# Four mixture-of-experts layers on one core: the phases of neighbouring scan pairs interleaved in the block loops

### What does this kernel compute?

```python
ek = jnp.exp(jnp.minimum(k, 30.0)); ekv = ek * v
def step(carry, x):
    a, b = carry
    ekv_t, ek_t = x
    a = a * decay + ekv_t
    b = b * decay + ek_t
    return ((a, b), (a, b))
_, (nf, df) = lax.scan(step, init, (ekv_t, ek_t))
_, (nb, db) = lax.scan(step, init, (ekv_t, ek_t), reverse=True)
num = nf + nb - ekv + euk * v
den = df + db - ek + euk
cond = sigmoid(r) * (num / jnp.maximum(den, 1e-08)) * (0.8 + 0.2 * tf)   # r is x
...
# per layer: logits, top k of E experts, softmax gates, act(t @ w1) @ w2, weighted sum
x = x + _L0_ffn_ref(_L0_cond_ref(x, side, side, ...), ...)   # E=16, top 4
x = x + _L1_ffn_ref(_L1_cond_ref(x, side, side, ...), ...)   # E=8, top 2
x = x + _L2_ffn_ref(_L2_cond_ref(x, side, side, ...), ...)   # E=16, top 2, one shared
x = x + _L3_ffn_ref(_L3_cond_ref(x, side, side, ...), ...)   # E=8, top 2, one shared
```

### Which lines change?

The order of the phases becomes pair p's 0 to 2, then pair p - 1's 7 and 8, then pair p's 3 to 6. The number of phases per block and the first block change with it, and ScalarE weighs a scan one block later than VectorE is given it. The order of the two loops over pairs in ScalarE's block also changes: all weighing, then all staging.

```diff
+def phase_order():
+
+    out = [(0, k) for k in range(7)]
+    for p in range(1, PAIRS_PER_LAYER):
+        out += [(p, k) for k in (0, 1, 2)] + [(p - 1, k) for k in (7, 8)] + [(p, k) for k in (3, 4, 5, 6)]
+    return out + [(PAIRS_PER_LAYER - 1, k) for k in (7, 8)]
+
+
 def pair_steps(l):

-    first = (2, 1, 1)[l]
-    per_step = (0.85, 1.75, 1.3)[l]
-    return {(p, k): first + int((p * PHASES + k) / per_step) for p in range(PAIRS_PER_LAYER) for k in range(PHASES)}
+    first = (2, 1, 3)[l]
+    per_step = (0.82, 1.55, 1.25)[l]
+    return {pk: first + int(n / per_step) for n, pk in enumerate(phase_order())}
...
                     for p in range(PAIRS_PER_LAYER):
-                        if r == made[p, 1]:
-                            weigh(Pair(l + 1, p), 0)
-                        if r == made[p, 2]:
-                            weigh(Pair(l + 1, p), 1)
+                        for i in range(2):
+                            if r == min(made[p, 1 + i] + 1, ly.nb + 2):
+                                weigh(Pair(l + 1, p), i)
+                    for p in range(PAIRS_PER_LAYER):
                         if r == min(made[p, PHASES - 1] + 1, ly.nb + 2):
                             stage(Pair(l + 1, p))
```

### What did one profiled run look like?

One profiled execution on the slowest core, in us unless ns is written; L12 is line 12 of the kernel. 1 busy time (PEld: TensorE's weight loads), 2 busy tenths in 40 slices (PEclk: granted clock), 3 DMA queues, 4 the chain that ended last, 5 costly groups with the idle time before them and its releaser, 6 DMA issues.

```text
span 788.7 us, 10868 instructions
## 1 busy us (share of the span) xinstructions
PE 643.6 (82%) x2684; PEld 391.3 (50%) x2705; DVE 407.2 (52%) x832; ACT 299.1 (38%) x780; POOL 358.8 (45%) x282
## 2 busy tenths in 40 slices
PE   0033669999999985889997987889999999999991
PEld 0032335656666642455555544555555656656660
DVE  6996937676777335567825455557044111212221
ACT  3324534555555431344435434445334222222220
POOL 4200136878877503267750416778504103444332
PEclk9999879999999998899999989999989999999996
DMA  7991664656655463588755457777495101323216
GB/s 264 433 298 47 237 211 68 162 122 144 133 123 116 89 217 86 115 254 236 207 67 200 117 159 189 167 198 160 58 411 165 47 20 30 54 41 48 41 21 186
DMA packets 65928, 117.23 MB, mean 149 GB/s; under 512 B 13248, under 2 KB 43424, under 8 KB 64720
## 3 DMA queue, kind: packets, MB, share of 16 engines
q1 hardware_dynamic: 42064, 83.18, 30.8%
q0 software_dynamic: 23808, 33.35, 24.3%
HBM read 80.63 MB, written 35.87 MB: 148 GB/s over the span
## 4 chain that ended last, share of the span: by engine, by line
PE 35%; DMA 9%; POOL 6%; issue 6%; DVE 3%; ACT 2%; SPq 1%; ACTq 0%; POOLq 0%; DVEq 0%
PE ps L731 15%; PE ps L754 7%; PE ps L615 5%; POOL acc_dram L536 4%; DMA xg<-xin_dram,idx_map 4%; DMA acc_dram<-yb,idx_map 3%; PE ps L632 3%; POOL xg L527 2%; DMA route<-acc_dram 2%; PE ps L712 2%; PE ps L742 2%; DVE route L1006 1%; PE ps L598 1%; SPq L396 1%; PE ps L624 1%
## 5 line engine op out<-in xcount | busy, mean ns | idle before, releaser
L536 POOL DMA_INDIRECT acc_dram<-yb,idx_map x124 | 204.1, 1646 | 207.6 <-ACT yb L969 163.8
L731 PE MATMUL ps<-arena,tT 128*128 x588 | 269.3, 589 | 0.6
L527 POOL DMA_INDIRECT xg<-xin_dram,idx_map x124 | 132.4, 1068 | 70.1 <-issue 34.4
L754 PE MATMUL ps<-arena,aT 128*128 (+1 forms) x588 | 154.8, 388 | 0.0
L731 PEld LDWEIGHTS ps<-arena,tT 128*128 128x128 f32 x588 | 109.8, 198 | 79.3 <-issue 71.1
L754 PEld LDWEIGHTS ps<-arena,aT 128*128 128x128 f32 (+1 forms) x588 | 100.5, 192 | 19.6 <-issue 11.3
L941 ACT ACTIVATE s<-ps 128x256 f32<-128x256 f32 (+2 forms) x124 | 50.3, 406 | 152.3 <-PE ps L731 152.3
L1006 DVE TENSOR_TENSOR act<-s,ps 128x176 f32<-128x176 f32 (+2 forms) x85 | 40.0, 471 | 120.7 <-ACT s L941 85.1
L969 ACT ACTIVATE yb<-ps,xg 128x256 f32<-128x256 f32 x124 | 58.8, 474 | 99.7 <-PE ps L754 92.9
L712 PE MATMUL ps<-ident,xg 128*128 128x128 f32 x248 | 51.7, 292 | 38.4 <-DMA xg<-xin_dram,idx_map 24.8
L742 PEld LDWEIGHTS ps<-ident,act 128*128 128x128 f32 (+1 forms) x294 | 39.1, 139 | 57.5 <-issue 52.3
(11 more groups left out here) (161 smaller groups left out, 710.2 us busy)
## 6 DMA issues: line engine op xcount, KB each, us to landing
arena<-in_w SPq DMA_DIRECT2D x18, 768.0 KB, 6.1
arena<-in_w SPq DMA_DIRECT2D x4, 3072.0 KB, 20.0
arena<-in_w SPq DMA_DIRECT2D x17, 480.0 KB, 6.8
route<-exp_dram SPq DMA_DIRECT2D x24, 256.0 KB, 4.8
arena<-in_w SPq DMA_DIRECT2D x1, 6144.0 KB, 20.7
xin_dram<-route SPq DMA_DIRECT2D x16, 256.0 KB, 2.5
exp_dram<-arena SPq DMA_DIRECT2D x4, 1024.0 KB, 7.0
acc_dram<-x_sb SPq DMA_DIRECT2D x4, 1024.0 KB, 4.9
```

Of the source, the lines that this page charges most:

```text
L527: pool.indirect_dma_start(out=xg[:, q, 0:ly.row], out_offset=None, in_=xin_dram[l], in_offset=bass.IndirectOffsetOnAxis(ap=idx_map[:, r:r ...
L536: pool.indirect_dma_start(out=acc_dram[l][q], out_offset=bass.IndirectOffsetOnAxis(ap=idx_map[:, r:r + 1].bitcast(U32), axis=0), in_=yb[:, ...
L731: mm = pe.matmul(to[:, 0:w], tT[:, g % 2, c, :], W[l][:, bass.ds(e, 1), w1_at(c) + o:w1_at(c) + o + w].rearrange("p o n -> p (o n)"), star ...
L754: mm = pe.matmul(y_ps[g % 2][:, 0:D], aT[0:w, g % 2, j, :], W[l][0:w, bass.ds(e, 1), w2_at(j):w2_at(j) + D].rearrange("p o n -> p (o n)"), ...
```

### What were the times without the change?

| | before |
|---|---|
| three runs, median (range), us | 792.86 (789.87 to 794.77) |
| profiled execution, its own time, us | 790.45 |
| its span, us | 788.7 |
| granted TensorE clock, mean share of full speed | 0.954 |
| PE busy, us (share of span) | 643.6 (82%) |
| DVE busy | 407.2 (52%) |
| POOL busy | 358.8 (45%) |
| ACT busy | 299.1 (38%) |

### What was expected?

The prediction took TensorE as full in layer 0 and its idle time in layers 1 and 2 as ended by gathers. From 792.9 us, less 3 for gathers, plus 1 for losses: about 790.9 us, range 781 to 799.

### Did it help?

Change in run time: -1.2%.

| | before | after |
|---|---|---|
| median (range), runs | 791.37 us (788.99 to 802.6), 6 | 780.6 us (774.95 to 785.09), 6 |
| ratio, 95% interval | | 0.988 (0.9843 to 0.9918) |
| profiled execution, its time / span, us | 790.45 / 788.7 | 774.95 / 773.2 |
| granted TensorE clock, mean | 0.954 | 0.957 |
| PE, DVE, POOL, ACT busy, us | 643.6, 407.2, 358.8, 299.1 | 640.0, 407.7, 357.1, 300.2 |

The change makes the kernel 1.2% faster, some 9.5 us. The ratio is taken from the fast executions alone, without the slow one of 802.6 us.

What follows compares the result with a forecast made beforehand.

Steps and rivals of the forecast that it cites:

- its fast end: Layers 1 and 2: ScalarE's waits set the gathers' lateness in full, about 779 us; faster by over 1% had chance 0.22.
- What the change takes away: ScalarE's wait for a forward scan before weighing it goes: 28.6 us over 17 waits, 1.7 us each.
- How that reaches the end: Layers 1 and 2: shorter waits free the scaled block, its scatter and the gather eight blocks on, 3 us.
- The term of 3 us: Layers 1 and 2: a fifth of the 15.5 us of gather waits goes, 3 us.
- In layer 0 it should buy nothing: Layer 0's loop: TensorE is busy 39.31 of 40 us, so moving scan phases there gains nothing.
- The last pair's reciprocals in layer 1: Layer 1's loop end: TensorE may wait for one or two reciprocals of 1.75 us, within 1 us net allowed.
- The way to the slow side: Layers 1 and 2: late reloads stall VectorE three to four us in two or three places, about 802 us; slower chance 0.18.

Runs made afterwards that it cites:

- the order alone: The changed kernel with ScalarE weighing in the block of the scan, as before; new order, pace and first blocks stay: 786.24 us, ratio 0.9951.
- the changed kernel once more: The changed kernel run again with no edit, on a second chip beside the kernel before: 779.74 us, ratio 0.9867.

### Why was the prediction right in its range and wrong in its mechanism?

Predicted were 790.9 us with 781 to 799 as the range, and a chance of 0.22 for faster by over 1%. Measured were 780.6 us at the median and a ratio of 0.988, which is 783 us from the 792.9 that the sum began with: at the fast end of the range (the median by itself lies 0.4 us below it), and not the likeliest case. That the range reached so far is partly luck: its fast end stood for gathers that come sooner, about 779 us, and the gathers didn't come sooner. The main cause of the gain is that ScalarE weighs a scan one block later. With that line alone changed the ratio was 0.989 (0.9837 to 0.9942), as good as the whole change, and TensorE's waits for ScalarE's copies of the transposed rows fell from 10.7 to 2.5 us; the new order and pace without it gave 0.995, with those waits at 11.8 us.

- **What the change takes away: right.** The prediction named ScalarE's 28.6 us of waiting for a forward scan as what goes. They fell to 3.7 us.
- **How that reaches the end: wrong.** The prediction led it through the scaled block, the scatter and the gather eight blocks on, and gave it a fifth of 15.5 us of gather waits, 3 us. The gathers didn't move: TensorE waited 24.8 us for them before and 25.1 us after. With the later weighing alone it was 21.9 us, but 22.4 us with the new order and pace alone too, where ScalarE waited longest, 40.4 us. The path was shorter. Behind the weighing in ScalarE's stream stands the copy of a later block's transposed rows, and TensorE waited for that copy. The term of 3 us for what shorter waits give was thus too small as well: the later weighing alone gave some 9 us.
- **The mean hid the cost.** The prediction spread 28.6 us over 17 waits as 1.7 us each, which buffers might cover. The ones that mattered were 3.8 us each, at the heads of the loops of layers 1 and 2, where VectorE makes a pair's products and first scan while the pipeline has no work in hand. TensorE lost 3.2 us there in layer 1 and 3.7 us in layer 2. At the end of each its granted clock fell to 1.2 GHz (from 326.5 and from 463.0 us), and four products behind it took 3.12 us for 1.88 and 2.69 us for 1.35. The rows that the prediction rested on missed both: they began at 328 and at 470 us, and the waits ended at 326.96 and 462.75, as the two loops' first products start at 316 and 453 us, not at 330 and 470. With the later weighing alone these heads came from 15.8 to 12.1 and from 14.3 to 10.0 us, the second in part by a higher clock (0.83 for 0.78).
- **"In layer 0 it should buy nothing": wrong.** The step read 39.31 busy of 40 us as a full engine. Loop 0 came from 152.8 to 149.3 us with the later weighing alone, because four block steps of 4.1 to 4.3 us became 3.34; TensorE had waited 2.4 us there for ScalarE's copies. In the same 40 us the busy time rose by 1.3% and the products by 3%, from 164 to 169. The Trainium skill, page "Perfetto Trace Analysis", section "Identifying the Most-Contended Engine", warns that matmul occupancy is a poor measure of how near TensorE is to its limit; this trace agrees by those two numbers.
- **The last pair's reciprocals in layer 1: the wait came, a cost clear of the noise didn't.** TensorE waited 2.19 us for them, and the last block was scaled 4.1 us later behind its neighbour. But the addition that opens the next layer came 3.3 us sooner behind that block, since the scatters before it had caught up. With this pace and the later weighing alone the ratio was 0.986 (0.9816 to 0.9901), no worse than without it (0.989), though these intervals don't exclude a cost of a few us.
- **The way to the slow side, reloads that land late: it showed only in small.** VectorE waited for no reloaded input before; after, it waited 6.6 us in 6 waits, 2.4 us at most, and not counting the late last block layer 1's loop stayed within 0.4 us of before. In the fastest kernel, with layer 1's old pace, these waits came to 11.0 us, 3.4 us at most.

Open in part: the change with layer 1's old pace took 771.69 us in four runs, a ratio of 0.977 (0.972 to 0.9812), about 1% ahead of the change. Most of that goes with the clock: its executions were granted 0.956 to 0.966, and at 0.956 and 0.966 it took 776.49 and 770.78 us, where the change took 776.6 us at 0.955 and 772.0 us at 0.965. Why these four were granted more, and whether the pace has a part in it, isn't shown.

### What carries over to other kernels?

Where an engine with an in-order stream does side work for another pipeline, put the side work's consumer where its producer is surely done; what it costs isn't its own wait but what stands behind it in the stream. Don't divide a total wait by its count: look at the longest ones and at what was due next on that engine, above all at a loop's head, and let the window begin at the loop's first product. A loop in which the engine is 98% busy can still have 2.3% to give, as layer 0's showed. And before an effect of 1% is explained, compare executions at like granted clocks.

### What did the runs show of the hardware?

One stage, from layer 3's logits to its first product, is the same code in all kernels, and took from 54.9 to 58.9 us. Its granted clock goes with it. Before, and after (the columns are PE, PEld, DVE, ACT, POOL busy and counts, clock, DMA share, GB/s):

```profile
579.00:638.00 59.00, 55.88 (x242) 35.89 (x241) 17.52 (x66) 20.99 (x38) 11.51 (x11) 0.94 0.46 168
```

```profile
566.00:622.00 56.00, 53.08 (x243) 33.88 (x244) 17.77 (x67) 20.96 (x38) 11.53 (x11) 1.00 0.49 181
```

With the full clock of 2.4 GHz granted throughout, the stage took 54.9 us (after); at a mean of 0.97 it took 56.6 and 56.9 us (the order alone, and the changed kernel once more), and at 0.94 some 58.2 to 58.9 us (before, the later weighing alone, and the change with layer 1's old pace), part of it at 1.2 GHz. TensorE was some 95% busy in all. So two executions can differ by 4 us in a stage that no edit touched, and a single pair of profiles can't size an effect of 1%. The same holds of whole executions: the changed kernel's slowest took 785.09 us at a mean clock of 0.947, its fastest 772.0 us at 0.965.
